# A small transformer tower on one core: the second chunk's gates spread by a DRAM round trip instead of TensorE, with orders changed

**Profile.** How to read it: one execution, slowest core, us unless ns; L and a number is a source line. 1 busy time by engine, 2 the same in 40 slices (tenths; PEclk the granted TensorE clock), 3 DMA queues, 4 the chain that set the end, 5 groups by cost and what they waited for, 6 DMA issues and landing times.

```text
span 47.9 us, 1080 instructions
## 1 busy us (share of the span) xinstructions
PE 43.6 (91%) x379; PEld 32.5 (68%) x379; DVE 32.3 (67%) x119; ACT 19.9 (42%) x43; POOL 10.4 (22%) x31
## 2 busy tenths in 40 slices
PE   0999999999999999995999999999999999999900
PEld 0331669487799886774888978698776776678600
DVE  2606989696348476586895997897796796993220
ACT  0822946540366515569688599555000002000200
POOL 3995005406004100385058300000000000000000
PEclk9999999999999999999999999999999999999997
DMA  0589994079999910000000000000000000000011
GB/s 0 33 311 402 405 311 184 2 144 349 425 425 425 387 51 0 0 7 0 0 0 0 0 0 0 0 14 0 0 0 0 0 0 0 14 0 0 0 41 41
DMA packets 1794, 4.75 MB, mean 99 GB/s; under 512 B 701, under 2 KB 766, under 8 KB 1534
## 3 DMA queue, kind: packets, MB, share of 16 engines
q1 hardware_dynamic: 1712, 4.61, 26.0%
q10 hardware_dynamic: 78, 0.08, 1.7%
HBM read 4.59 MB, written 0.10 MB: 98 GB/s over the span
## 4 chain that ended last, share of the span: by engine, by line
PE 91%; DVE 3%; issue 1%
PE ps_d L912 13%; PE ps_a L903 10%; PE ps_d L744 9%; PE ps_a L773 9%; PE ps_c L903 7%; PE ps_b L903 7%; PE ps_p L940 5%; PE ps_c L820 2%; PE ps_a L813 2%; PE ps_c L787 2%; PE ps_p L753 2%; PE ps_b L808 2%; PE ps_p L871 1%; PE ps_c L802 1%; PE ps_a L779 1%; PE ps_d L871 1%
## 5 line engine op out<-in xcount | busy, mean ns | idle before, releaser
L912 PE MATMUL ps_d<-hid,w 128*64 128x192 f32 x64 | 6.5, 336 | 0.0
L651 DVE TENSOR_TENSOR xd<-ps_p,xT 128x384 f32<-128x384 f32 x8 | 4.5, 556 | 2.2 <-PE ps_p L940 2.2
L744 PE MATMUL ps_d<-warm 128*128 128x512 bf16 x10 | 4.5, 613 | 1.2 <-DVE warm L474 1.2
L414 ACT COPY ysum<-ps_d 128x192 f32<-128x192 f32 x2 | 0.6, 319 | 11.4 <-PE ps_d L912 11.4
L912 PEld LDWEIGHTS ps_d<-hid,w 128*64 128x64 f32 x64 | 4.1, 136 | 1.7 <-issue 1.4
L337 ACT COPY packed<-img 128x336 f32<-128x336 f32 x4 | 3.3, 817 | 3.4 <-DMA img<-in_img 3.4
L773 PE MATMUL ps_a<-packed,tokw 128*64 128x192 f32 x48 | 4.3, 330 | 0.0
L773 PEld LDWEIGHTS ps_a<-packed,tokw 128*64 128x64 f32 x48 | 3.5, 137 | 1.0 <-issue 0.8
L306 POOL TENSOR_TENSOR rstd<-mv,half_neg 96x2 f32<-96x2 f32 x3 | 2.2, 731 | 7.2 <-DVE mv L529 7.2
L940 PE MATMUL ps_p<-dT,both 40*128 40x384 f32 x8 | 3.5, 440 | 0.0
L903 PE MATMUL ps_a<-xT,w 64*128 64x192 f32 x24 | 2.7, 339 | 0.5 <-DVE xT L604 0.5
(11 more groups left out here) (165 smaller groups left out, 89.7 us busy)
## 6 DMA issues: line engine op xcount, KB each, us to landing
w<-in_ffn SPq DMA_DIRECT2D x2, 1024.0 KB, 6.0
img<-in_img SPq DMA_DIRECT2D x4, 344.0 KB, 4.0
w<-in_ffn SPq DMA_DIRECT2D x1, 512.0 KB, 8.0
tokw<-in_tokw SPq DMA_DIRECT2D x1, 416.0 KB, 4.7
out_dram<-res SPq DMA_DIRECT2D x2, 48.0 KB, 1.6
small<-in_small ACTq DMA_DIRECT2D x1, 81.8 KB
small<-in_small SPq DMA_DIRECT2D x1, 52.0 KB, 3.3
```

Of the source, the lines that this page charges most:

```text
L651: nc.vector.tensor_tensor(xd[:, k, :].rearrange("p (q n) -> p q n", q=2), ps_p[:, 0:2 * CTOK].rearrange("p (q n) -> p q n", q=2), two, ALU ...
L744: mm(free_bank[:, first:first + columns], warm[:, 0:128], warm[:, 0:columns], start=True, stop=True)
L912: last = mm(ps_y[h * C:(h + 1) * C, chunk_cols(c)], w3_of(h * PAIRS + p), hid[:, p, h, chunk_cols(c)], start=(p == 0), stop=(p == PAIRS - 1))
```

**Old kernel.**

| what | value |
|---|---|
| median time of three runs | 50.94 us |
| profiled execution, its own time | 49.64 us |
| span of the profiled execution | 47.9 us |
| TensorE (PE) matmuls busy | 43.6 us, 91% |
| VectorE (DVE) busy | 32.3 us, 67% |
| ScalarE (ACT) busy | 19.9 us, 42% |
| GpSimd (POOL) busy | 10.4 us, 22% |
| TensorE's share of the chain that ended last | 91% |

**Computes.**

```python
logits = jnp.einsum('bsd,de->bse', x, gate_w) + gate_b
probs = jax.nn.softmax(logits, axis=-1)
top_probs, top_idx = jax.lax.top_k(probs, 2)
top_probs = top_probs / jnp.sum(top_probs, axis=-1, keepdims=True)
dispatch = jnp.sum(jax.nn.one_hot(top_idx, n_experts, dtype=x.dtype) * top_probs[..., None], axis=-2)
h1 = jnp.einsum('bsd,edh->bseh', x, w1)
h2 = jnp.einsum('bsd,edh->bseh', x, w2)
hidden = jax.nn.silu(h1) * h2
expert_out = jnp.einsum('bseh,eho->bseo', hidden, w3)
return jnp.einsum('bseo,bse->bso', expert_out, dispatch)
```

**Patch.** The gates of the second chunk (units 4 to 7) no longer go through `spread`. ScalarE copies them from PSUM to SBUF (`copy_gates`), SyncE writes them to a DRAM scratch and waits for it, and then SyncE and ScalarE each issue two reads that repeat the rows over one half of the partitions, one for units 4 and 5 and one for units 6 and 7. `weigh` of these units takes the gates from SBUF and waits for both halves. `high_part(1)` and `low_part(1)` go.

Besides, `up(0, 7)` moves behind `up(1, 3)`, all four late `weigh` come ahead of `hidden(4)`, `mask(0)` comes ahead of a dummy and of `y_to_T(0)`, `rstd_rows(0)` ahead of `logits(0)`, two dummy matmuls are added behind it, and `centre_b2`, `centre_h0` and `whole_residual(0)` move back in their engines' lists.

```diff
+BROADCAST = ((4, 6), (6, 8))
+SENT = (1,)
+UPS = [(0, 0), (0, 1), (0, 2), (0, 3), (0, 4), (0, 5), (0, 6), (1, 0), (1, 1),
+       (1, 2), (1, 3), (0, 7), (1, 4), (1, 5), (1, 6), (1, 7)]
...
+        gT = sb("gT", [HALF, CHUNKS, 2 * CTOK])
+        gates = sb("gates", [128, UNITS, 2 * CTOK])
+        gates_dram = nc.dram_tensor("gates_dram", (CHUNKS, HALF, 2 * CTOK), F32, kind="Internal").ap()
...
+        def gates_to(n, h):
+            k0, k1 = BROADCAST[n]
+            return gates[h * C:(h + 1) * C, k0:k1, :].rearrange("p k n -> p (k n)")
+
+        def gates_from(n, h):
+            k0, k1 = BROADCAST[n]
+            r = h * QUADS + k0 % QUADS
+            row = gates_dram[k0 // QUADS, r:r + k1 - k0].rearrange("(a j) n -> a (j n)", a=1)
+            return row.to_broadcast([C, (k1 - k0) * 2 * CTOK])
...
+            for c in SENT:
+                sp.wait_ge(gates_copied, SENT.index(c) + 1)
+                sp.dma_start(gates_dram[c], gT[:, c, :]).then_inc(s_sent[SENT.index(c)], 16)
+                sp.wait_ge(s_sent[SENT.index(c)], 16)
+                for n in range(len(BROADCAST)):
+                    sp.dma_start(gates_to(n, 0), gates_from(n, 0)).then_inc(s_gates[n], 16)
...
             power(0, 1)
-            whole_residual(0)
             power(1, 1)
             power(2, 1)
+            whole_residual(0)
             whole_residual(1)
...
+            def copy_gates(c):
+                act.wait_ge(dT_psum, c + 1)
+                nc.scalar.copy(gT[:, c, :], ps_o[c][0:HALF, 0:2 * CTOK]).then_inc(gates_copied, 1)
+
+            def read_gates(n):
+                act.wait_ge(s_sent[0], 16)
+                nc.scalar.dma_start(gates_to(n, 1), gates_from(n, 1)).then_inc(s_gates[n], 16)
...
             silu(5)
+            copy_gates(1)
             silu(6)
-            high_part(1)
+            read_gates(0)
+            read_gates(1)
             silu(7)
...
             def weigh(k):
-                dve.wait_ge(D_psum, k + 1)
+                sent = [n for n, (k0, k1) in enumerate(BROADCAST) if k0 <= k < k1]
+                if sent:
+                    dve.wait_ge(s_gates[sent[0]], 32)
+                    spread = gates[:, k, :]
+                else:
+                    dve.wait_ge(D_psum, k + 1)
+                    spread = ps_p[:, 0:2 * CTOK]
...
             weigh(2)
-            low_part(1)
+            hidden(1)
             weigh(3)
-            hidden(1)
+            hidden(2)
+            hidden(3)
             weigh(4)
-            hidden(2)
             weigh(5)
-            hidden(3)
             weigh(6)
+            weigh(7)
             hidden(4)
-            weigh(7)
...
+            mask(0)
             keep_clock(1, ps_b[1])
             y_to_T(0)
-            mask(0)
...
+            rstd_rows(0)
             logits(0)
-            rstd_rows(0)
+            keep_clock(2, ps_a[0])
...
             spread(2)
-            up(0, 7)
             up(1, 1)
-            spread(3)
-            up(1, 2)
             pe.wait_ge(s_w3, 16)
             down(0, 0)
             down(0, 1)
-            spread(4)
-            up(1, 3)
+            spread(3)
+            up(1, 2)
             down(0, 2)
             down(0, 3)
-            spread(5)
-            up(1, 4)
+            up(1, 3)
             down(0, 4)
             down(0, 5)
-            spread(6)
-            up(1, 5)
+            up(0, 7)
             down(0, 6)
             down(0, 7)
-            spread(7)
+            up(1, 4)
+            up(1, 5)
             up(1, 6)
```

More of the change, by code:

```diff
@@ L46 @@
 UNITS = CHUNKS * QUADS
-UPS = [(0, 0), (0, 1), (0, 2), (0, 3), (0, 4), (0, 5), (0, 6), (1, 0), (0, 7),
-       (1, 1), (1, 2), (1, 3), (1, 4), (1, 5), (1, 6), (1, 7)]
+BROADCAST = ((4, 6), (6, 8))
+SENT = (1,)
+UPS = [(0, 0), (0, 1), (0, 2), (0, 3), (0, 4), (0, 5), (0, 6), (1, 0), (1, 1),
+       (1, 2), (1, 3), (0, 7), (1, 4), (1, 5), (1, 6), (1, 7)]
 SMALL, SMALL_COLS, MAPS_COLS = {}, 0, 0
@@ L221, in vit_tower @@
         both_ready, D_psum, xd_ready = sem("both_ready"), sem("D_psum"), sem("xd_ready")
+        gates_copied = sem("gates_copied")
+        s_sent = [sem(f"s_sent{c}") for c in SENT]
+        s_gates = [sem(f"s_gates{n}") for n in range(len(BROADCAST))]
         gates_up, silu_done = sem("gates_up"), sem("silu_done")
@@ L648, in weigh @@
             def weigh(k):
-                dve.wait_ge(D_psum, k + 1)
+                sent = [n for n, (k0, k1) in enumerate(BROADCAST) if k0 <= k < k1]
[5 more added lines that the diff above has]
+                    spread = ps_p[:, 0:2 * CTOK]
                 two = xT[:, chunk_cols(k // QUADS)].rearrange("p (a n) -> p a n", a=1).to_broadcast([128, 2, CTOK])
                 nc.vector.tensor_tensor(xd[:, k, :].rearrange("p (q n) -> p q n", q=2),
-                                        ps_p[:, 0:2 * CTOK].rearrange("p (q n) -> p q n", q=2), two, ALU.mult
+                                        spread.rearrange("p (q n) -> p q n", q=2), two, ALU.mult
                                         ).then_inc(xd_ready, 1)
@@ L682, in _ @@
             pack_low(2)
-            centre_b2()
             add_bias(0)
@@ L687, in _ @@
             stats_in(0)
-            centre_h0(0)
+            centre_b2()
             scale_in(0)
@@ L693, in _ @@
             row_max(0)
+            centre_h0(0)
+            scale_in(1)
             centre_h0(1)
-            scale_in(1)
             copy_yT(1)
@@ L908, in down @@
             def down(c, p):
-                pe.wait_ge(dT_ready, CHUNKS)
+                pe.wait_ge(gates_copied, len(SENT))
                 pe.wait_ge(hid_ready, c * QUADS + p // 2 + 1 + (c == CHUNKS - 1 and p == PAIRS - 1))
```

**Outcome.** Run time went up by 1.4%.

The changed kernel took 50.67 us in the median of ten runs (50.10 to 53.72), the kernel before, run beside it, 50.39 us (49.53 to 55.52). The ratio of the two is 1.0145, 95% interval 1.0089 to 1.0201: the change made the kernel slower by about 0.7 us, by the interval 0.4 to 1.0 us. Both medians contain longer runs, some of them with TensorE at a lower granted clock for a while, which the ratio leaves out. The profiled execution took 50.10 us (49.64 before), with a span of 48.3 us (47.9), and is among the shortest of the kernel after.

A forecast was written before the change was run, and what follows sets the result against it. TensorE was taken to bound the kernel: 50.94 us less 0.7 for four spreads plus 0.3 lost earlier gives about 50.5 us; scatter and the profiled 49.64 put the likeliest case at 50.3, range 49.2 to 51.5 us.

The forecast's parts named there:

- 0.3 us lost in both together, after slack: Attention part: mask(0), 0.33 us, ahead of the transposes and two dummies, 0.22 us each, before the first up cost 0.3 us.
- the worth of a spread: Expert part on TensorE: each of the four removed spreads saves about 0.18 us net, about 0.7 us in all.
- the gates should just arrive: Before up(1, 4), near 37.7 us: gates of units 4 and 5 there at 35.5 to 37.5, others up to 1 us later.
- The strongest way to a slower time: DRAM round trip lands 1.5 us later than counted, TensorE stands before up(1, 4), end at about 51.7 us.

**Why the prediction was wrong.**

A hair faster was forecast (50.3 us against 50.94); the kernel became slower by a ratio of 1.0145, about 0.7 us. The time itself, 50.67 us, lay in the range, but by luck: the kernel before, run beside it, took 50.39 us in the median and not the 50.94 from which the forecast started, and that hid most of the loss.

**Main cause.** Changes of order on TensorE in the attention part, which have nothing to do with the gates: the mask matmul put ahead of the transposes of y, and two dummy matmuls put ahead of the first up, into a gap that logits(0) already filled. Made alone, with the spreads kept, the changes in the attention part cost a ratio of 1.0133, 0.66 us on 49.77. With everything else of the change, undoing the mask's move brought 1.0145 down to 1.0064 and removing the dummies brought it to 1.0083. In the traces the stretch from the second convolution to project(0), the first matmul that needs the copied yT, grew from 1.41 to 1.80 us by the mask, and that from project(0) to the first up from 8.98 to 9.36 by the dummies.

**The step that failed: "0.3 us lost in both together, after slack".** The prediction named the pieces, a mask of 0.33 us and two dummies of 0.22 us each, 0.77 us in all, and then took off 0.47 us as slack. The runs show no slack: 0.39 us lost by the mask and 0.37 by the dummies. In its old place the mask matmul ran while VectorE copied yT. Ahead of the transposes it delays that copy, which starts 0.39 us later behind the convolution (1.30 us instead of 0.91), and TensorE then waits 0.22 us for it. As for the dummies, TensorE did idle 0.54 us before the first up in the kernel before. But the change also exchanges logits(0) and rstd_rows(0): logits(0), which before ran ahead of rstd_rows(0), now stands in that gap. It ends at 22.62 us in the chain, and the xT for which the first up waits is there at 22.58; of the 0.54 us that the dummies then take, 0.37 are loss. The exchange by itself costs nothing, as the kernel without the dummies shows (8.99 us to the first up). Without the exchange the dummies should just have fitted, by an estimate from the rows before (rstd_rows ends at 21.93, and 0.54 us later is 22.47, where the first up started at 22.45); no run tried that. No row stood behind the slack: a new list of TensorE with start times would have shown that the gap was taken.

**Right: the worth of a spread.** 0.18 us each, 0.7 in all, was the difference between an up with a spread and one without. When the second chunk's `weigh` took other data, loaded early, so that nothing had to travel, the stretch from the second transposes to the output's matmuls shrank from 13.97 to 13.28 us, and the kernel's ratio to the one before was 0.990.

**The second failed step: "the gates should just arrive".** The first pair was there at 37.58 us, near the late bound of 37.5, and up(1, 4) at 38.53 indeed did not wait. But the forecast gave a read 2 to 4 us and let the second pair follow within 1 us; the second pair landed 1.6 us behind the first, at 39.14, its last read 4.99 us after its issue. And the forecast asked only whether the up matmuls would wait. The one that waited was down(1, 0): VectorE works its list in order, hidden(4) stands behind weigh(6) and weigh(7), and those stand behind the second pair. TensorE idled 0.41 us there in the changed kernel. In four profiles with this order the output's matmuls started 5.8 us behind the landing of the second pair, and the stretch from the second transposes to them took 13.80 to 14.15 us as the reads landed sooner or later, 13.97 before the change. So the route through DRAM, with the attention part put back, came out at 1.0037 instead of the 0.990 that it was worth without the travel. With hidden(4) moved ahead of weigh(7), and the reads still late, it came out at 0.9936: most of the route's gain was lost to the list order behind a late read, and none because the spreads were cheap.

**On the reads.** Four reads of 192 KB, each onto one half of the partitions, went out on two queues at once and landed 3.7 us (SyncE's) and 4.5 us (ScalarE's) after issue in the median. The Trainium skill, page "DMA: Bandwidth & Descriptors", section "Rules for kernel authors", advises against two transfers to disjoint partition halves, since both spread over the same 16 engines and serialize. The trace fits that, with both queues' reads under way in the same 5.5 us (33.60 to 39.14) and taking 3.1 to 5.0 us each; but no run here put the halves in one transfer, so whether that would land earlier is open.

**The sum that the runs give.** Instead of 0.7 us gained and 0.3 lost: 0.66 us lost in the attention part, and 0.18 us lost on the route (1.0037), where 0.5 us had been to gain (0.990). Together 0.84 us, against 0.72 us measured for the whole change (1.0145 on 49.77), which agrees within the intervals.

**The strongest way to a slower time** was told as the round trip landing 1.5 us late, TensorE standing before up(1, 4), and 51.7 us. The reads did land late, but the wait came before down(1, 0) and cost a few tenths; most of the loss came from the term that had been written down as 0.3.

**What to carry to other kernels.**

An idle gap in a chain can be filled once: when a change moves two things near the same gap, write down the new list of that engine with start times, and see what the gap still holds. A matmul that ran in the shadow of another engine's copy can cost its full length as soon as it is put ahead of what starts that copy. When data are to arrive by DMA, don't ask only whether their direct consumer waits: go down the list of the engine that consumes them, since everything behind it waits too, and put what is ready ahead of what must still land.

**What the runs showed of the hardware that was not expected.**

The write of 12 KB to DRAM was seen by SyncE 1.40 us after its issue, less than the 1.6 us of the output's 48 KB. The four broadcast reads, 768 KB, were slower than expected: in the page's slices they moved at most 290 GB/s, where the weights reach 434 GB/s, though the DMA engines were at least 90% busy in either case. From one profile to the next the last of them took 4.99 to 5.34 us to land, for the same four reads. Which of the repeated source rows, the half partitions or the two queues makes them slow was not tried.
